# Start of the staging and one half tile of a feature-interaction kernel: pieces of a store, a second buffer for shifted rows, a tile of 64 rows worked as 128

## The diff under test

- The first chunk is stored in four pieces as its gathers land (two behind field 20, one behind field 34, one behind field 39), in place of two stores behind all 39; later chunks are stored in six pieces, one behind each of the six pair loads of a step on SyncE's queue.
- The shifted rows of step 1 go to a second buffer, which lies in tiles 10 to 17 of the odd slot of `x0_pair` (until the pairs of step 1 come there); VectorE multiplies them at the end of round 0, where GpSimd did. The pair parts of step 1 that lie there (`OTHER_PARTS`) are loaded once layer 0 of step 1 is done.
- The shifted rows of step 2 are loaded as soon as layer 0 of step 0 is done.
- ScalarE starts its pair loads of step 0 when the shifted rows of step 0 have landed, where it started them when the first chunk was stored; those of step 1 are issued within round 0 and behind round 0.
- In tile `LAST` the matmul with `w_lo` goes over 128 rows, the upper 64 of `w_lo` being zeros, and stands in the third of the three groups (`s_lows`) in place of the first (`s_highs`).

```diff
+OTHER_PARTS = tuple(PARTS.index(x) for x in UG)
+FIRST_PARTS = tuple(k for k in range(len(PARTS)) if k not in OTHER_PARTS)
...
+PIECES = ((0, 10, 0), (0, 10, F), (10, 20, 0), (10, SHIFTS - 1, F), (20, 30, 0), (30, F, 0))
+FIRST_PIECES = ((0, SHIFTS, 0), (0, SHIFTS - 1, F), (SHIFTS, 34, 0), (34, F, 0))
+FIRST_BATCHES = (SHIFTS, 34, F)
...
+    a, b = UG[0][0], UG[-1][1]
+    first_shift, first_rep = x0_pair[0:ROWS0, 1, a:a + TILES0, :], x0_pair[0:ROWS0, 1, b - 1, :]
+    assert a + TILES0 <= b - 1
+    def shift_of(s):
+        return (first_shift, first_rep) if s == 1 else (x_shift[:, :, :], x_rep[:, :])
+    def shifts_landed(s):
+        return s_shift[min(s, 2)], 2 * SLOTS * 16 * max(1, s - 1)
+    def stored(c):
+        return 16 * (len(FIRST_PIECES) + len(PIECES) * c)
...
-            def store(c):
-                sp.wait_ge(s_emb[c % 2], 16 * F * (c // 2 + 1))
+            def store(c, piece):
+                f0, f1, at = piece
                 e = emb[:, c % 2, :].rearrange("b (f d) -> b f d", d=D)
-                for row, n in ((0, F), (F, SHIFTS - 1)):
-                    sp.dma_start(bass.AP(x0_dram.tensor, row * PITCH + c * CHUNK * D, [[D, CHUNK], [PITCH, n], [1, D]]),
-                                 e[:, 0:n, :]).then_inc(s_st, 16)
+                sp.dma_start(bass.AP(x0_dram.tensor, (at + f0) * PITCH + c * CHUNK * D, [[D, CHUNK], [PITCH, f1 - f0], [1, D]]),
+                             e[:, f0:f1, :]).then_inc(s_st, 16)
             def load_shifts(s):
-                if s:
-                    sp.wait_ge(s_l0, s)
+                if s >= 2:
+                    sp.wait_ge(s_l0, s if s > 2 else 1)
+                shift, repeated = shift_of(s)
                 for j in range(SLOTS):
                     tiles = len(range(j, SHIFTS, SLOTS))
                     rows = slice(j * F, (j + 1) * F)
-                    sp.dma_start(x_shift[rows, 0:tiles, :],
+                    sp.dma_start(shift[rows, 0:tiles, :],
                                  bass.AP(x0_dram.tensor, j * PITCH + s * N, [[PITCH, F], [SLOTS * PITCH, tiles], [1, N]])
-                                 ).then_inc(s_shift, 16)
-                    sp.dma_start(x_rep[rows, :], bass.AP(x0_dram.tensor, s * N, [[PITCH, F], [1, N]])
-                                 ).then_inc(s_shift, 16)
-            def load_pairs(i):
-                for part in range(len(PARTS)):
-                    if i >= 2:
-                        sp.wait_ge(*part_made(AT[2, i - 2], part))
-                    load_rows(sp, i, part, 0, QUARTER, S - QUARTER)
-                    if PARTS[part][1] > LAST:
-                        load_last(sp, i, part)
-            store(0)
-            sp.wait_ge(s_st, 32)
+                                 ).then_inc(shifts_landed(s)[0], 16)
+                    sp.dma_start(repeated[rows, :], bass.AP(x0_dram.tensor, s * N, [[PITCH, F], [1, N]])
+                                 ).then_inc(shifts_landed(s)[0], 16)
+            def load_middle(i, part):
+                load_rows(sp, i, part, 0, QUARTER, S - QUARTER)
+                if PARTS[part][1] > LAST:
+                    load_last(sp, i, part)
+            for k, count in enumerate(FIRST_BATCHES):
+                sp.wait_ge(s_first[k], 16 * (count - (FIRST_BATCHES[k - 1] if k else 0)))
+                for piece in FIRST_PIECES:
+                    if piece[1] == count or (k == 0 and piece[2]):
+                        store(0, piece)
+            sp.wait_ge(s_st, stored(0))
             sp.wait_ge(s_xz, 1)
             load_shifts(0)
-            load_pairs(0)
+            for part in range(len(PARTS)):
+                load_middle(0, part)
             load_shifts(1)
-            load_pairs(1)
+            for part in FIRST_PARTS:
+                load_middle(1, part)
             load_shifts(2)
+            sp.wait_ge(s_l0, 2)
+            for part in OTHER_PARTS:
+                load_middle(1, part)
+            sp.wait_ge(s_emb[1], 16 * F)
+            for piece in PIECES:
+                store(1, piece)
             for i in range(STEPS):
                 c, q = divmod(i + 3, QS)
                 if q == 0 and c < CHUNKS:
-                    sp.wait_ge(s_st, 32 * (c + 1))
+                    sp.wait_ge(s_st, stored(c))
                 if i + 3 < STEPS:
                     load_shifts(i + 3)
-                if q == QS - 1 and c + 1 < CHUNKS:
-                    store(c + 1)
-                if i + 2 < STEPS:
-                    load_pairs(i + 2)
+                c, q = divmod(i + 5, QS)
+                if q == 0 and c < CHUNKS:
+                    sp.wait_ge(s_emb[c % 2], 16 * F * (c // 2 + (c % 2)))
+                for part in range(len(PARTS)):
+                    if i + 2 < STEPS:
+                        sp.wait_ge(*part_made(AT[2, i], part))
+                        load_middle(i + 2, part)
+                    if q == 0 and c < CHUNKS:
+                        store(c, PIECES[part])
...
+                    landed = s_emb[c % 2] if c else s_first[next(k for k, n in enumerate(FIRST_BATCHES) if f < n)]
...
-                at = (n + 1 if n < 2 else s + 3) if n < 2 or l == 2 else None
+                at = 2 if n == 1 else s + 3 if l == 2 else None
...
-                    last = nc.tensor.matmul(z_ps[0][:, :], w_32[0:n, plain_at(0, t), :], x_shift[0:n, t, :],
+                    last = nc.tensor.matmul(z_ps[0][:, :], w_32[0:n, plain_at(0, t), :], shift_of(s)[0][0:n, t, :],
                                             start=(t == 0), stop=(t == TILES0 - 1))
...
-                    if t == LAST:
-                        nc.tensor.matmul(z_ps[l][:, :], w_lo[0:HALF, w, :], x[0:HALF, :], start=False, stop=False)
-                    else:
+                    if t < LAST:
...
                     x = s_high[:, slot, t - a, :] if t == LAST else s_low[:, slot, t - a, :]
+                    if t == LAST:
+                        nc.tensor.matmul(z_ps[l][:, :], w_lo[:, split_at(l, t), :], x, start=False, stop=False)
                     last = nc.tensor.matmul(z_ps[l][:, :], w_hi[:, split_at(l, t), :], x, start=False, stop=(t == LAST))
...
-            def load_outer(n, part):
+            def load_outer(i, part):
+                load_rows(act, i, part, 1, 0, QUARTER)
+                load_rows(act, i, part, 1, S - QUARTER, S)
+            def load_next(n, part):
                 l, s = ORDER[n]
+                if n == 0 and part in FIRST_PARTS:
+                    load_outer(1, part)
                 if l == 2 and s + 2 < STEPS:
-                    act.wait_ge(s_st, 32 * ((s + 2) // QS + 1))
+                    act.wait_ge(s_st, stored((s + 2) // QS))
                     act.wait_ge(*part_made(n, part))
-                    load_rows(act, s + 2, part, 1, 0, QUARTER)
-                    load_rows(act, s + 2, part, 1, S - QUARTER, S)
+                    load_outer(s + 2, part)
...
-            act.wait_ge(s_st, 32)
             act.wait_ge(s_xz, 1)
-            for i in range(2):
-                for part in range(len(PARTS)):
-                    load_rows(act, i, part, 1, 0, QUARTER)
-                    load_rows(act, i, part, 1, S - QUARTER, S)
+            act.wait_ge(*shifts_landed(0))
+            for part in range(len(PARTS)):
+                load_outer(0, part)
...
+                    if n == 0:
+                        for part in OTHER_PARTS:
+                            load_outer(1, part)
...
+                nc.vector.tensor_copy(w_lo[HALF:S, last_at, :], zeros[HALF:S, :])
...
-            dve.wait_ge(s_shift, 2 * SLOTS * 16)
-            for a, b in POOL0:
-                nc.vector.tensor_tensor(x_shift[:, a:b, :], x_shift[:, a:b, :],
-                                        x_rep[:, :].unsqueeze(1).to_broadcast([ROWS0, b - a, N]),
-                                        ALU.mult).then_inc(s_p0, 1)
+            def products0(s):
+                dve.wait_ge(*shifts_landed(s))
+                shift, repeated = shift_of(s)
+                for a, b in POOL0:
+                    nc.vector.tensor_tensor(shift[:, a:b, :], shift[:, a:b, :],
+                                            repeated.unsqueeze(1).to_broadcast([ROWS0, b - a, N]),
+                                            ALU.mult).then_inc(s_p0[0], 1)
+            products0(0)
...
                 lows(n, 2)
+                if n == 0:
+                    products0(1)
```

More of the change, by code:

```diff
@@ L154, in build @@
     s_emb, s_st = [sem("emb_gathered_even"), sem("emb_gathered_odd")], sem("x0_stored")
-    s_shift = sem("shifts_loaded")
+    s_first = [sem(f"emb_gathered_first_{k}") for k in range(len(FIRST_BATCHES))]
+    s_shift = [sem("shifts_loaded_0"), sem("shifts_loaded_1"), sem("shifts_loaded")]
     s_pair = [[sem(f"pairs_loaded_{p}_{part}") for part in range(len(PARTS))] for p in ("even", "odd")]
-    s_p0, s_l0 = sem("layer0_products_ready"), sem("layer0_done")
+    s_p0, s_l0 = [sem("layer0_products_ready_dve"), sem("layer0_products_ready")], sem("layer0_done")
```

(27 more changed lines are left out.)

## The program it belongs to

```python
e = jnp.stack([tbl_f[ids[:, f]] for f in range(39)], axis=1)     # (1024, 39, 16)
x0 = xk = e
for idx, (W, b) in enumerate(params):                            # W: (39, 39, 128), then (39, 64, 128) twice
    z = relu(jnp.einsum('bhd,bkd,hks->bsd', x0, xk, W) + b[None, :, None])
    if idx != 2:
        xk = z[:, :64, :]
        direct.append(z[:, 64:, :])
    else:
        direct.append(z)
logit = jnp.sum(jnp.concatenate(direct, axis=1), axis=-1)        # (1024, 256)
h = jnp.concatenate([logit, dense_ctx], axis=1)
h = jnp.maximum(h @ W_top1 + b_top1, 0.0)
h = jnp.maximum(h @ W_top2 + b_top2, 0.0)
y = h @ W_top3
```

## The kernel as it stood

| what | value |
| --- | --- |
| time, median of 3 | 1352.78 us |
| the profiled execution's own time | 1353.04 us |
| its span in the profile | 1351.2 us |
| TensorE busy in the span | 1218.4 us (90%) |
| VectorE busy | 1095.3 us (81%) |
| GpSimd busy | 854.9 us (63%) |
| mean granted TensorE clock | 0.982 |
| 200 to 1280 us: TensorE busy, VectorE busy, granted clock, DMA share | 1079.57 us, 990.56 us, 1.00, 0.90 |
| 0 to 80 us: TensorE busy | 0.00 us |
| 80 to 200 us: TensorE busy | 79.85 us of 120 |
| 1280 us to the end: TensorE busy | 58.98 us |

### One profiled run, no edit

The page is one execution under the profiler, slowest core; times in us unless marked ns, Lnnn a source line. Parts: engine busy times, 40 slices in busy tenths (PEclk is TensorE's granted clock), DMA queues, the critical chain, the costliest instruction groups (busy, mean ns, idle before and its releaser), DMA issues.

```text
span 1351.2 us, 11404 instructions
## 1 busy us (share of the span) xinstructions
PE 1218.4 (90%) x3832; PEld 724.2 (54%) x3832; DVE 1095.3 (81%) x740; ACT 544.2 (40%) x575; POOL 854.9 (63%) x506
## 2 busy tenths in 40 slices
PE   0027779999999999999999999999999999999978
PEld 0014436566555656556656655565655555666546
DVE  2014669999899989998999989998999899999972
ACT  0001334444444444444444444443444444444434
POOL 6776557767676787776776767677875454552210
PEclk9997879999999999999999999999999999999989
DMA  5297398899998999899998999899999998886210
GB/s 109 31 224 185 68 210 188 188 183 179 212 193 187 200 207 192 198 199 214 196 195 184 178 207 195 188 197 206 193 199 193 219 196 187 190 188 160 58 42 1
DMA packets 203903, 234.43 MB, mean 173 GB/s; under 512 B 82818, under 2 KB 94963, under 8 KB 203844
## 3 DMA queue, kind: packets, MB, share of 16 engines
q1 hardware_dynamic: 147300, 151.41, 53.6%
q10 hardware_dynamic: 46560, 79.72, 26.5%
q0 software_dynamic: 9984, 2.58, 1.9%
HBM read 229.83 MB, written 3.81 MB: 173 GB/s over the span
## 4 chain that ended last, share of the span: by engine, by line
PE 84%; DMA 5%; POOL 3%; DVE 3%; issue 2%; ACT 1%; SPq 0%; DVEq 0%; ACTq 0%
PE z_ps L394 30%; PE z_ps L347 15%; PE z_ps L370 8%; PE z_ps L361 7%; PE z_ps L362 7%; PE z_ps L386 5%; DMA x_rep<-x_scratch 4%; PE z_ps L378 4%; PE z_ps L379 4%; POOL emb L302 3%; PE z_ps L359 2%; DVE s_low L670 1%; DVE prod L659 1%; DVE prod_ps L645 1%; POOL x_shift L310 1%
## 5 line engine op out<-in xcount | busy, mean ns | idle before, releaser
L317 POOL TENSOR_TENSOR plow<-prod,p_high 128x1024 fp32r<-128x1024 f32 x128 | 304.7, 2386 | 338.8 <-ACT p_high L505 337.5
L394 PE MATMUL z_ps<-prod,w 128*128 128x512 f32 x1024 | 460.0, 592 | 0.0
L496 ACT CAST s_high<-prod_ps 128x1536 fp32r<-128x1536 f32 (+1 forms) x192 | 249.6, 1300 | 488.1 <-DVE prod_ps L645 334.2
L659 DVE TENSOR_TENSOR prod<-x_pair,x_dup 128x2048 f32<-128x2048 f32 x192 | 438.1, 2282 | 4.0 <-DMA x_pair<-x_scratch 2.0
L645 DVE TENSOR_TENSOR prod_ps<-x_pair,x_dup 128x1536 f32<-128x1536 f32 (+1 forms) x192 | 304.2, 1584 | 78.5 <-DMA x_pair<-x_scratch 33.5
L302 POOL DMA_INDIRECT emb<-tbl,ids_all x312 | 301.8, 967 | 80.8 <-issue 73.3
L670 DVE TENSOR_TENSOR s_low<-prod_ps,s_high 128x1536 fp32r<-128x1536 f32 (+1 forms) x192 | 268.1, 1396 | 60.2 <-ACT s_high L496 60.1
L347 PE MATMUL z_ps<-x_shift,w 117*128 117x512 f32 (+1 forms) x448 | 210.3, 611 | 105.3 <-DVE x_shift L692 90.0
L394 PEld LDWEIGHTS z_ps<-prod,w 128*128 128x128 f32 x1024 | 193.7, 189 | 194.3 <-issue 184.0
L310 POOL TENSOR_TENSOR x_shift<-x_shift,x_rep 117x2048 f32<-117x2048 f32 (+1 forms) x62 | 249.5, 4028 | 22.8 <-DMA x_rep<-x_scratch 22.3
L361 PE MATMUL z_ps<-s_high,w_hi 128*128 128x512 f32 x448 | 216.1, 482 | 20.2 <-ACT s_high L496 14.4
(11 more groups left out here) (62 smaller groups left out, 535.2 us busy)
## 6 DMA issues: line engine op xcount, KB each, us to landing
x_pair<-x_scratch ACTq DMA_DIRECT2D x192, 256.0 KB, 8.9
x_pair<-x_scratch SPq DMA_DIRECT2D x96, 512.0 KB, 9.4
x_shift<-x_scratch SPq DMA_DIRECT2D x64, 546.0 KB
x_pair<-x_scratch ACTq DMA_DIRECT2D x128, 192.0 KB, 9.2
x_pair<-x_scratch SPq DMA_DIRECT2D x64, 384.0 KB, 7.8
x_shift<-x_scratch SPq DMA_DIRECT2D x32, 468.0 KB
x_pair<-x_scratch SPq DMA_DIRECT2D x64, 128.0 KB, 8.7
x_rep<-x_scratch SPq DMA_DIRECT2D x96, 78.0 KB
```

Of the source, the lines that this page charges most:

```text
L317: nc.gpsimd.tensor_tensor(plow[:, at:at + 2, :], prod[:, at:at + 2, :], p_high[:, 2 * j:2 * j + 2, :].bitcast(FP32), ALU.subtract).then_in ...
L394: last = nc.tensor.matmul(z_ps[l][:, :], w_32[:, plain_at(l, t), :], prod[:, U_SLOT[k] + t - a, :], start=False, stop=False)
L496: nc.scalar.copy(s_high[:, g % 2, 0:b - a, :], prod_ps[:, 0:b - a, :]).then_inc(s_hs, 1)
L659: nc.vector.tensor_tensor(prod[:, at:at + b - a, :], x0_pair[:, s % 2, a:b, :], x_in(l, s)[:, :].unsqueeze(1).to_broadcast([S, b - a, N]), ...
```

## Timing with the edit

Change in run time: -2.3%.

| | before | after |
| --- | --- | --- |
| time, median of 4 runs | 1352.88 us (1352.43 to 1353.16) | 1322.0 us (1319.7 to 1325.34) |
| ratio, 95% interval | | 0.9774 (0.9751 to 0.9797) |
| span of the profiled execution | 1351.2 us | 1323.5 us |
| TensorE busy | 1218.4 us | 1195.3 us |
| VectorE busy | 1095.3 us | 1102.6 us |

The kernel is 30.9 us faster. Its times spread over 5.6 us, where those of before lie within 0.7 us, and the profiled execution after (1325.34 us) is the slowest of the four; the two profiles differ by 27.7 us.

A forecast was written before the change was run, and what follows sets the result against it. The prediction took TensorE alone as the bound from 200 to 1280 us and loads before that. From 1352.8 us it took 26 for the half tile and 14 for the start: 1313 us, range 1300 to 1332.

The forecast's parts named there:

- the half tile: 64-row w_lo matmul: costs 0.43 us a round beyond an ordinary one; 128 rows gain 26 us over some 60 rounds.
- The start: Before 200 us, bound by loads: earlier stores, shifted rows and step 1's rows together give 14 us.
- VectorE's slack covers it: Steady steps: VectorE's slack of about 1.7 us in 36.5 covers the 0.86 us a step gets shorter, though not by much.
- The six-piece stores move nothing on TensorE's path: Chunk stores in six pieces: no gain or loss on TensorE's path; VectorE's extra 4 us counted inside the start.
- Its first half: Step 0's start: 4 us from the first store, 9 us from faster shifted rows, some given back by later pairs.
- the 12 us of the forecast: Step 1's shifted rows: expected some 12 us earlier on the clock, containing most of the first two gains.
- The way to the other side: Six chunk boundaries: gathers ahead of pair loads starve VectorE 8 us each, 64 rows cost nothing: 1387 us; slower 0.04.

The follow-up runs named there:

- The half tile alone: The kernel before with only the w_lo matmul of tile LAST over 128 rows, zeros in the upper 64, in the third group: 1331.95 us.
- the start alone: The kernel after with the w_lo matmul back over 64 rows in the first group; new start and stores in pieces stay: 1345.18 us.

## Review

### Why the prediction was right, and where it was too high

The forecast was 1313 us, 1300 to 1332, against a measured 1322.0 us; direction and main cause held, and the size was 40 us where 30.9 came. Most of the 30.9 us is the half tile: alone it took the kernel from 1352.5 to 1331.95 us, 20.5 us. The start, with the stores in pieces, took 7.3 us alone. The remaining 3.1 us lie within the spread of the times.

**The half tile is the main cause, and this was right.** The step was: a matmul over 64 rows costs 0.43 us a round beyond an ordinary one, TensorE alone bounds some 60 of the 64 rounds, and that gives 26 us. In the rounds from step 3 to step 31 the kernel after takes 999.77 us where before took 1023.03, 0.415 us a round. That it is the row count was measured: with the matmul moved but still over 64 rows the kernel took 1351.14 us, and at the same place over 128 rows, with zeros in the upper half, 1331.95 us. In the trace the 64-row matmul and the one behind it take 0.42 + 0.43 us where two of 128 rows take 0.46. The 0.2 us that each of the two loses is about the length of a weight load, and the trace has these two weight loads (0.18 and 0.19 us) start with their matmuls and not 0.23 us ahead, as the others do. That the lost time is these two loads, no longer hidden under the matmul before, is a reading of the trace; no run separates it from another reason. The Trainium skill, in "TensorEngine Tiling (Array Packing)", Key Properties, says that changing the tiling mode drains TensorE. A drain ahead of the 64-row matmul and ahead of the one behind it would fit these rows; that a 64-row matmul changes the mode here, no run shows.

**"VectorE's slack covers it" was only half right.** The half tile alone brought 20.5 us (1331.95 against 1352.5 us), not 26. With the two old stores per chunk, SyncE was held for 16.23 us at a chunk's boundary before it issued the next pairs, and VectorE waited for them six times, up to 4.2 us. The slack, 1.7 us in a step of 36.5, was an average, and these waits stand together at the chunk boundaries. In the kernel before, VectorE waited there for 21.6 us in all and TensorE was so slow that none of it reached TensorE; with each step 0.85 us shorter, part of it did: the rounds from step 3 to step 31 gave 19.2 us and not 23.3. The critical chain then ran over a pair load of 8.47 us.

**"The six-piece stores move nothing on TensorE's path" was wrong in the company of the half tile.** Alone it holds: with the half tile put back, the same rounds took 1022.91 us against 1023.03. With it, VectorE's longest wait for pairs is 2.7 us where it was 4.2 with the old stores, and those rounds take 999.77 us in place of 1003.87. Three other kernels with the new stores and the 128-row tile took 1001.51 to 1002.10 us, with longest waits of 3.1 to 3.5 us, so the stores return 2 to 4 us. This compares kernels that differ in the start as well; no run changed the stores alone.

**The start was the mis-sized term: 14 us forecast, 7.3 us measured** with the start alone (1345.18 us). Its first half was right: the first shifted rows were multiplied at 75.13 us where it was 87.56, so layer 0 of step 0 began 12.4 us sooner. The last of their loads was issued 5.6 us sooner (4 were forecast) and the rows were ready 13.8 us behind it where that had taken 20.7, a gain of 6.9 us (9 were forecast). Step 1's rows were taken up at 110.94 us where it was 122.92, the 12 us of the forecast. The failing step was to carry the 12 us by which step 1's rows come sooner through to the end.

Two things take it back by layer 0 of step 2, which begins only 7.3 us sooner (152.25 against 159.50 us). First, GpSimd: it issues 78 gathers, most of them 1.25 us apart, before it makes round 0's two `plow` tiles, the low parts that TensorE needs. The first began at 106.17 us before, at 106.23 us after and at 106.80 us with the start alone, although the round began 12 us sooner; TensorE waited 7.2 us for the two with the start alone, 5.4 of them behind one gather of 2.97 us. Second, the loads: from 60 to 140 us the DMA engines moved 203 GB/s at a share of 0.99, where before they were as busy until 128 us (0.98) and then had room (0.11 from 128 to 136 us); and step 1's late pair parts, whose place the second buffer of shifted rows takes, are asked for only when layer 0 of step 1 is done.

With the last 8 gathers moved behind `plow`, layer 0 of step 1 began at 113.97 us in place of 122.71, but VectorE then waited 7.08 us for those pairs, layer 0 of step 2 began at 152.19 us, and the kernel took 1324.12 us against 1322.0. With the store of the second chunk held back until these pairs have landed as well it was 152.58 us and 1322.36 us. Each fix changed which engine waited. That GpSimd's gathers delay layer 0 of step 1 is shown by moving them; that the loads' own bytes set when the late pairs land is argued from the share, since no run loaded less. In the profile of after itself both showed, TensorE waiting 1.1 us for `plow` and VectorE 6.91 us for the pairs, and layer 0 of step 2 began at 155.63 us, in the slowest of its four executions. What the pairs would do if loaded ahead of step 2's shifted rows stays open.

**The way to the other side did not come.** It had VectorE starved by 8 us at each of six chunk boundaries; from 200 to 1230 us the longest wait for pairs was 2.7 us, and waits for pairs came to 16.6 us in all, with none of TensorE's beside.

### What to carry to other kernels

Where TensorE is the bound, look at the starts around a matmul of fewer rows: here a 64-row tile cost nearly two full matmuls more, and padding it with zeros was worth 19 us. A sign of it is in the trace: a weight load that starts with its matmul and not ahead of it. Waits of a second engine that cost nothing while the first is saturated are a bill that falls due when the first gets faster; read them before adding up the gain. And in a start that loads, compare the bytes that must land with the rate, and look at the order of work on the engine that gathers: here two such limits stood side by side, and taking one away only changed who waits.

### What the runs showed of the hardware that was not expected

- A matmul over 64 rows is no cheaper than one over 128 (its own duration is 501 ns, that of the fp32r matmuls with `p_high` 392 ns) and the matmul behind it adds 0.43 us too, where 0.23 is usual. Layer 0's tiles of 117 and 78 rows show no such cost: eight of 117 rows add 3.44 us to the chain and six, two of 78 rows among them, 2.58 us (0.43 each), as eight plain fp32 matmuls of 128 rows add 3.43.
- In all 64 rounds the weight load of the 64-row matmul started within 0.01 us of the matmul itself; with 128 rows in its place it started 0.22 to 0.24 us ahead.
- The issue of two stores in 64-byte runs (312 and 152 KB) held SyncE for 16.23 us, and they landed 19.3 and 21.9 us after it; the pair loads of 512 KB behind it landed in 8.9 us. The small runs are not the whole of it: the same two stores for the first chunk, at 56.68 us in the kernel before, held SyncE for 4.00 us, and four pair loads at 80.37 us in the kernel after, issued behind others, held it for 16.68 us.
- TensorE's granted clock falls to 0.50, the lower of its two levels (1.2 GHz), for some microseconds in the start, after waits of 4.7 to 6.1 us (92 to 96 us, 128 to 132 us and 144 to 148 us in the profile after). The fp32r matmuls there start 0.43 us apart (129.35, 129.78, 130.21) where 0.23 is usual. Layer 0 of step 1, which used to follow a wait of 6.03 us, took 8.57 us for its 14 matmuls; it took 6.17 us in the kernel after, which did not wait ahead of it. The row does not explain all: the first layer 0 of the kernel before took 8.45 us too, while the granted clock from 80 to 100 us reads 1.00.
